# Wide attention: sums and projections in other turns of a head, parts of the maxima made by POOL

**Trace summary.** One profiled execution on the slowest core, in us unless ns is written; L12 is line 12 of the kernel. 1 busy time (PEld: TensorE's weight loads), 2 busy tenths in 40 slices (PEclk: granted clock), 3 DMA queues, 4 the chain that ended last, 5 costly groups with the idle time before them and its releaser, 6 DMA issues. The chain is left out here.

```text
span 3918.0 us, 48379 instructions
## 1 busy us (share of the span) xinstructions
PE 3382.9 (86%) x18383; PEld 1216.1 (31%) x18383; DVE 2698.0 (69%) x3937; ACT 2023.3 (52%) x2756; POOL 1411.0 (36%) x904
## 2 busy tenths in 40 slices
PE   3999997839999967888888768999999999999987
PEld 2333332413333323111111442333333333333325
DVE  4777776467777753999999446666666666666623
ACT  1455554305555523999999314444444444444443
POOL 0233331101111100000000006877777777778770
PEclk7899998859999977555555768999999999999998
DMA  3111111020100101111120000001000000000000
GB/s 109 50 41 37 51 34 33 17 89 22 34 25 20 37 25 45 12 19 16 15 19 6 0 14 14 14 14 27 14 14 14 14 14 14 14 14 14 14 1 11
DMA packets 72084, 97.08 MB, mean 25 GB/s; under 512 B 49325, under 2 KB 51373, under 8 KB 70830
## 3 DMA queue, kind: packets, MB, share of 16 engines
q1 hardware_dynamic: 61038, 80.31, 8.6%
q0 software_dynamic: 10816, 13.68, 1.4%
HBM read 53.94 MB, written 19.01 MB: 19 GB/s over the span
## 5 line engine op out<-in xcount | busy, mean ns | idle before, releaser
L1371 POOL TENSOR_TENSOR wi_acc<-wi_acc,wi_pr 128x1024 f32<-128x1024 f32 x448 | 1053.9, 2353 | 299.7 <-ACT wi_pr L1565 254.5
L601 DVE TENSOR_REDUCE na_pmax<-ps 128x1 f32<-128x512 f32 (+2 forms) x1360 | 761.2, 606 | 249.9 <-PE ps L514 164.0
L1565 ACT ACTIVATE wi_pr<-ps,d_undo 128x1024 f32<-128x1024 f32 x512 | 562.4, 1113 | 706.2 <-PE ps L1401 682.1
L591 ACT ACTIVATE na_pr<-ps 128x1024 f32<-128x1024 f32 (+7 forms) x768 | 591.2, 775 | 594.8 <-PE ps L480 478.9
L1620 DVE TENSOR_REDUCE wi_pmax<-ps 128x1 f32<-128x512 f32 x1024 | 659.4, 686 | 331.2 <-PE ps L1443 329.3
L962 PE MATMUL ps<-di_qs,di_ks 72*128 72x512 bf16 x1024 | 528.6, 620 | 83.2 <-ACT ps L990 28.2
L973 DVE TENSOR_REDUCE di_m_head<-ps 128x1 f32<-128x1024 f32 x512 | 580.6, 1212 | 12.4 <-PE ps L962 12.4
L990 ACT ACTIVATE ps<-ps,di_m_head 128x1024 f32<-128x1024 f32 x512 | 557.1, 1091 | 21.6 <-DVE di_m_head L973 21.6
L511 PE MATMUL ps<-na_ks,na_qs 96*128 96x512 bf16 (+3 forms) x1366 | 450.6, 364 | 105.4 <-DMA na_ks<-k_parts 104.2
L1415 PE MATMUL ps<-wi_pr,wi_v 128*64 128x512 f32 x2048 | 521.8, 632 | 1.2 <-ACT wi_pr L1565 1.2
L463 POOL DMA_DIRECT2D num_den<-na_us x256 | 138.8, 576 | 932.8 <-ACT na_us L582 930.8
(11 more groups left out here) (252 smaller groups left out, 3116.8 us busy)
## 6 DMA issues: line engine op xcount, KB each, us to landing
wi_qq<-wi_high SPq DMA_DIRECT2D x32, 256.0 KB, 4.2
na_qs<-q_parts SPq DMA_DIRECT2D x54, 96.0 KB
na_ks<-k_parts SPq DMA_DIRECT2D x54, 96.0 KB
q_parts<-na_qp SPq DMA_DIRECT2D x9, 512.0 KB
k_parts<-na_kp SPq DMA_DIRECT2D x9, 512.0 KB
bf_tu<-f_up POOLq DMA_DIRECT2D x9, 512.0 KB, 5.1
bf_td<-f_down POOLq DMA_DIRECT2D x9, 512.0 KB, 6.2
di_qs<-dq_parts SPq DMA_DIRECT2D x144, 32.0 KB
```

Of the source, the lines that this page charges most:

```text
L591: nc.scalar.activation(pr[:, n % RING, 0:m], src, ACT.Exp).then_inc(exped.sem, 1)
L601: nc.vector.tensor_reduce(pmax[:, j:j + 1], ps[:, MAXB[j % len(MAXB)], 0:m], AX.X, ALU.max).then_inc(max_out.sem, 1)
L1371: nc.gpsimd.tensor_tensor(part, so_far, pr[:, n % RING, :], ALU.add).then_inc(summed.sem, 2 if t == 1 else 1)
L1565: nc.scalar.activation(pr[:, n % RING, :], ps[:, slot(n):slot(n) + 2, :].rearrange("p a b -> p (a b)"), ACT.Exp, scale=w["d_undo"][:, inde ...
```

**Timings so far.**

| | before |
|---|---|
| time, median of 3 runs (lowest to highest) | 3921.89 us (3916.42 to 3923.04) |
| the profiled execution: its time, its span | 3919.76 us, 3918.0 us |
| busy in the whole span: PE, DVE, ACT, POOL | 86%, 69%, 52%, 36% |
| busy in 2770 to 2980 us, inside the wide attention: PE, DVE, ACT, POOL | 196.27, 143.54, 95.38, 161.27 of 210 us |
| granted TensorE clock in that stretch | 0.95 |

**Computes.**

```python
def _L1_attn_b_ref(x, W_Q, b_Q, W_K, b_K, W_V, b_V, W_O, b_O):
    Q = jnp.einsum('btd,hkd->bthk', x, W_Q) + b_Q
    K = jnp.einsum('btd,hkd->bthk', x, W_K) + b_K
    V = jnp.einsum('btd,hkd->bthk', x, W_V) + b_V
    scores = jnp.einsum('bqhk,bshk->bhqs', Q, K) / jnp.sqrt(jnp.asarray(d_head, x.dtype))
    attn = jax.nn.softmax(scores, axis=-1)
    out_h = jnp.einsum('bhqs,bshk->bqhk', attn, V)
    return jnp.einsum('bqhk,hdk->bqd', out_h, W_O) + b_O
```

**Change tried.** The places at which a head's sums, projections of queries and keys, and projections of V are done become other ones, and the projection of V is done at two places instead of one. The scaling of the maxima and their cutting into parts goes from DVE to POOL, which does it ahead of the additions of tiles n = 20 and n = 1 of a head (n = 11 for the second half of head 0); DVE keeps the reduction.

```diff
-            if h < H - 1 and at == V_AT:
-                order += [("a", "v", h + 1, v) for v in range(V_ENTRIES)]
+            if h < H - 1 and at in V_AT:
+                order += [("a", "v", h + 1, V_AT.index(at))]
...
-SUM_AT, QK_AT, V_AT, OUT_AT = ((1, 1), (2, 1)), ((0, 1), (0, 2)), (1, 2), ((4, 1), (5, 1))
+SUM_AT, QK_AT, V_AT, OUT_AT = ((0, 2), (1, 2)), ((0, 1), (1, 1)), ((2, 1), (2, 2)), ((4, 1), (5, 1))
 TURN_LOW, TURN_HIGH, TURN_HIGH_FIRST = (12, 1), (2, 2), (6, 1)
+CUT_FIRST, CUT_LOW, CUT_HIGH = 11, 20, 1
...
             @block.gpsimd
             def _(pool):
+                def cut_maxima(h, half):
+
+                    ready = maxed.base + 8 * h + 4 * half
+                    i = slice(half * TT // 2, (half + 1) * TT // 2)
+                    pool.wait_ge(maxed.sem, ready + 1)
+                    nc.gpsimd.tensor_scalar(nmax[:, i], rmax[:, i], -1.0 / UNIT, None, ALU.mult).then_inc(maxed.sem, 1)
+                    pool.wait_ge(maxed.sem, ready + 2)
+                    if h >= 1:
+                        pool.wait_ge(given.sem, given.base + number["turn", h - 1, 2 * half + 1] + 1)
+                    nc.gpsimd.tensor_copy(mparts[:, i, 0], nmax[:, i]).then_inc(maxed.sem, 1)
+                    pool.wait_ge(maxed.sem, ready + 3)
+                    nc.gpsimd.tensor_tensor(mparts[:, i, 1], nmax[:, i], mparts[:, i, 0], ALU.subtract).then_inc(maxed.sem, 1)
+
                 nc.gpsimd.memset(kh[HD:KR, :, :], UNIT).then_inc(cleared.sem, 1)
+                pool.wait_ge(cleared.sem, cleared.base + 1)
+                cut_maxima(0, 0)
                 for h in range(H):
                     for n in range(NP):
                         half, t = divmod(n, TT)
+                        if h == 0 and n == CUT_FIRST:
+                            cut_maxima(0, 1)
+                        if h < H - 1 and n == CUT_LOW:
+                            cut_maxima(h + 1, 0)
+                        if h >= 1 and n == CUT_HIGH:
+                            cut_maxima(h, 1)
...
@@ DVE, cut_maxima(h, half)
+                    if h >= 1:
+                        dve.wait_ge(maxed.sem, ready - 4)
                     nc.vector.tensor_reduce(rmax[:, i], pmax[:, :].rearrange("p (i c) -> p i c", c=CH)[:, i, :], AX.X,
                                             ALU.max).then_inc(maxed.sem, 1)
-                    dve.wait_ge(maxed.sem, ready + 1)
-                    nc.vector.tensor_scalar(nmax[:, i], rmax[:, i], -1.0 / UNIT, None, ALU.mult).then_inc(maxed.sem, 1)
-                    dve.wait_ge(maxed.sem, ready + 2)
-                    if h >= 1:
-                        dve.wait_ge(given.sem, given.base + number["turn", h - 1, 2 * half + 1] + 1)
-                    nc.vector.tensor_copy(mparts[:, i, 0], nmax[:, i]).then_inc(maxed.sem, 1)
-                    dve.wait_ge(maxed.sem, ready + 3)
-                    nc.vector.tensor_tensor(mparts[:, i, 1], nmax[:, i], mparts[:, i, 0], ALU.subtract).then_inc(maxed.sem, 1)
```

More of the change, by code:

```diff
@@ L1424, in project_qk, with project_v @@
                                          stop=True).then_inc(given.sem, 1)
-                def project_v(h):
-                    for v in range(V_ENTRIES):
+                def project_v(h, banks):
+                    for v in banks:
                         out = entry("v", h, v)
@@ L1480, in between @@
                         project_qk(h + 1, range(2 * QK_AT.index(at), 2 * QK_AT.index(at) + 2))
-                    if h < H - 1 and at == V_AT:
-                        project_v(h + 1)
+                    if h < H - 1 and at in V_AT:
+                        project_v(h + 1, [V_AT.index(at)])
                     if h >= 2 and h % 2 == 0 and at in OUT_AT:
@@ L1498, in _ @@
                 project_qk(0, range(CH))
-                project_v(0)
+                project_v(0, range(V_ENTRIES))
                 pe.wait_ge(dup_high.sem, dup_high.base + 64)
@@ L1531, in take_high, with take_v @@
                                              bias=w["d_bias"][:, h:h + 1]).then_inc(cast.sem, 1)
-                def take_v(h):
-                    for v in range(V_ENTRIES):
+                def take_v(h, banks):
+                    for v in banks:
                         e = number["v", h, v]
@@ L1556, in _ @@
                 take_high(0, range(CH))
-                take_v(0)
+                take_v(0, range(V_ENTRIES))
                 take_turn(0, 0)
@@ L1576, in _ @@
                         take_high(h + 1, range(2 * QK_AT.index(at), 2 * QK_AT.index(at) + 2))
-                    if h < H - 1 and at == V_AT:
-                        take_v(h + 1)
+                    if h < H - 1 and at in V_AT:
+                        take_v(h + 1, [V_AT.index(at)])
                     if h < H - 1 and at == TURN_LOW:
```

**Estimate beforehand.** TensorE sets the pace; 3.26 + 2.6 + 1.58 = 7.4 us per head, 15 times, is 111 us, less 15 us given back by POOL leaves 96 us, or 3826 us, stated as 3828. Range 3800 to 3872 us.

**Outcome.** Faster: a run takes 3.1% less time than it did.

The changed kernel took 3798.26 us (median of 4 runs, 3788.57 to 3803.41) against 3921.07 us before: 122.8 us less, a ratio of 0.9686 (95% interval 0.9664 to 0.9708). The profiled execution spans 3801.7 us, 116.3 us less than before.

A forecast was written before the change was run, and what follows sets the result against it.

The forecast's parts named there:

- The wait it caused: Middle of a head: TensorE idles 3.26 us because DVE reduces late and no bank comes free; the change removes it.
- The low clock behind it: After the mid-head wait: matmuls run about 7 us at 1.2 GHz, some 2.6 us more per head to be saved.
- The wait at the first maximum of a head: Start of a new head: first maximum waits 1.58 us for the bank the second reciprocal holds; earlier sums remove it.
- What POOL would give back: POOL, with additions and six small operations, has little slack: 1 us per head given back, 15 us in all.
- the ring of four buffers: Between POOL and TensorE: should hide most of the delay where TensorE is quicker than two POOL additions.
- The rival, slower at about 3950 us: Small POOL operations cost about 2.2 us each, POOL needs 89 us per head, stalls mid-head exponentials 2 us; slower 0.06.

**Why the prediction missed: the direction and the places were right, the gain was taken too small.**

The forecast was 3828 us with a range of 3800 to 3872 and faster at 0.91; measured were 3798.26 us, just below the range, and 122.8 us saved where 93 were forecast.

A head is told in two halves here, cut where the context is copied out of PSUM; the busy times of one head stand for heads 1 to 14, whose halves became 31.0 us (first) and 81.9 us (second) shorter together.

**The main cause.** In the middle of each head DVE cut eight maxima into parts with tiny operations, two of which ended only when a POOL addition ended. One took 2.23 us for 8 columns; with POOL's additions there cut to 8 columns it took 0.17 us, and with the parts moved to POOL alone the kernel took 3828.86 us, 92.1 us less. With the new places of sums and projections alone it took 3875.12 us, 45.9 us less. So the move to POOL is worth 92.1 us taken first and 76.9 us taken second, of 122.8 us for both.

**The wait it caused: right.** The forecast took 3.26 us per head for TensorE's wait for maxima in the middle of a head. The idle time of that half head fell from 3.66 to 0.42 us, 3.24 us less.

The Trainium skill, in "SBUF — State Buffer", section "Who interferes with whom", states that a VectorE instruction with two SBUF inputs contends with a GpSimd one that reads SBUF, that a `tensor_scalar` in a two-port mode does too, and that the later one blocks fully until the first has ended. The trace agrees for the `tensor_tensor`: it began at 3053.14 us, just behind the start of a POOL addition, and ended at 3055.37, where that addition ended at 3055.35. The `tensor_scalar` ended at 3052.90 us, where the addition ahead ended at 3052.87; whether it ran in a two-port mode the trace doesn't show. The rows of the kernel before:

```profile
3050.52 2.35 POOL L1371 TENSOR_TENSOR wi_acc<-wi_acc,wi_pr 128x1024 f32<-128x1024 f32 x1
3052.17 0.73 DVE L1632 TENSOR_SCALAR wi_nmax<-wi_rmax 128x8 f32<-128x8 f32 x1
3053.01 2.34 POOL L1371 TENSOR_TENSOR wi_acc<-wi_acc,wi_pr 128x1024 f32<-128x1024 f32 x1
```

**The low clock behind it: right.** The forecast put 2.6 us per head on the stretch at 1.2 GHz that follows the wait. The same 177 matmuls of the second half took 2.70 us less at the granted clock of 1.00 than at 0.92, a mean that held 6.8 us at 0.50. That the idle time lets the clock fall was shown by filling it with repeated score matmuls: idle 0.67 us instead of 3.26, clock 1.00, and 34.1 us less for the whole kernel although more was computed.

The Trainium skill, in "TensorE: Matmul & The Clock Gate", Part 1, states that TensorE's clock is halved when the engine has been idle and comes back with work. The trace agrees: the granted clock fell to 0.50 at 3055.1 us, inside the wait, and was 1.00 again at 3062.0 us, with TensorE at work.

**The wait at the first maximum of a head: right.** The forecast took 1.58 us for the bank that the second reciprocal of the head before held. The idle time of the first half of a head fell from 1.58 us to nothing, with the new places alone as well; with the parts on POOL and the old places it stayed.

**What POOL would give back: the step that failed.** The forecast gave back 1 us per head, 15 us in all, because POOL's additions and six small operations would fill a head of 82 us nearly. The load was sized about right: heads 1 to 14 of the changed kernel took 82.3 us on average. POOL does 30 additions in a head (the forecast counted 31), and eight of them in a row took 19.84 us in the kernel before, 2.48 us from one to the next; 30 of these and twice 0.74 us for the small operations are 76 us, an estimate. What failed is the step from a nearly full POOL to a loss of TensorE. In heads 1 to 14 nothing was given back: with the parts on POOL and the old places the first half of a head took 45.09 us against 45.08 before, and the second half 37.70 us, in which TensorE works 37.28 us. The 0.42 us left are a wait for ACT's copy of the turned maxima, which the kernel before has too. In these heads ACT waited for POOL 6.2 us in all, against 5.7 us before, and POOL still waited for ACT 91.8 us, 6.6 us per head. Only the first half of the last head became longer, once, by 0.90 us. What the ring of four buffers did towards this was not tested.

**What was left out of the sum.** The new order also made TensorE's own busy time shorter: the same 210 matmuls of the first half of a head took 42.87 us instead of 43.50, at a clock of 1.00 in both, 0.63 us per head or 8.8 us in fourteen. With the new places alone the number is the same 42.87. The single matmuls didn't get faster (the means of each kind agree within 3 ns); what shrank is the distance between neighbours of different kinds. So the four matmuls of a sum took 1.01 us up to the next group when scores followed them, in the kernel before:

```profile
3008.45 1.08 PE L1462 MATMUL ps<-wi_acc,ones 128*64 128x512 f32 x4
3009.46 0.60 PE L1398 MATMUL ps<-wi_qq,wi_kk 128*128 128x512 f16 x2
```

and 0.91 us when context matmuls followed, in the changed kernel:

```profile
2951.89 1.08 PE L1484 MATMUL ps<-wi_acc,ones 128*64 128x512 f32 x4
2952.80 1.89 PE L1437 MATMUL ps<-wi_pr,wi_v 128*64 128x512 f32 x8
```

**The balance.** The forecast summed to 96 us saved, and the traces have 118.7 us inside the attention. Of the 22.7 us between, 14.1 are POOL (15 given back, 0.9 measured). The first halves saved 31.0 us where 1.58 us in 15 heads are 23.7, which is 7.3 us more and holds the 8.8 us of busy time. The second halves came out 0.7 us above their terms. The measured 122.8 us are of medians; the two profiled executions lie 116.3 us apart, and the 6.5 us between are less than the spread of the changed kernel's runs (3788.57 to 3803.41).

**The rival, slower at about 3950 us, fell with its price.** It had POOL's small operations at 2.2 us each. They took 0.20 to 0.23 us: on POOL they stand in one order with the additions, so they never meet one that is under way.

**What to carry to other kernels.**

When a tiny operation of DVE has a duration many times that of its size, see whether its end falls on the end of a POOL operation; if so, the cure is to put it into POOL's own order, and it was cheap there although POOL was busy 71.7 of a head's 80.6 us, since POOL still waited for its input 6.6 us per head. Price an idle time of TensorE with the stretch at the low clock behind it: here 3.24 us of idle time cost 2.70 us more, and filling the wait with useless matmuls won that back. Gains at two places of one chain aren't simply additive where both touch the same low-clock stretch: 45.9 and 92.1 us alone were 122.8 us together.

**What the runs showed of the hardware that had not been expected.**

- The same wait of 3.25 us was followed by a cheaper stretch at the low clock when only the first turns of the head had been rearranged: the half head's mean clock was 0.96 instead of 0.92, and its matmuls took 38.94 instead of 39.99 us. The first matmul behind the wait still ran at full speed (0.37 us instead of 0.58), and the clock was at 0.50 for 3.4 us instead of 6.8. One head of the kernel before had the cheaper stretch as well: its half took 42.54 us, where the other thirteen took 43.55 to 43.74, and its clock was at 0.50 from 2515.8 to 2519.2 us. What sets the moment of the fall was not tested.
- Waits of 0.64, 0.67 and 1.58 us left the granted clock at 1.00; those of 3.25 us did not.
- The order of matmuls alone changed the busy time of TensorE by 0.63 us in 43.50, with the same count and the same clock.
- POOL additions of 2.35 us in a row started 2.48 us apart (19.84 us for eight), so its busy share understates how full it is.
- Half heads without the low clock repeat to 0.02 us: the second halves of heads 1 to 14 took 37.71 or 37.72 us in the changed kernel, so terms of half a microsecond per head could be read from one profile. With the low clock they don't: the second half of head 0 took 46.09 us in the kernel before and 47.44 us with the wait filled in heads 1 to 14, whose edit doesn't touch it.
